# Routed experts of a decoder layer: full tiles taken in pairs, the up product in fp32r passes

## What was changed

The first 50 tiles are taken as 25 pairs of two full tiles of one expert, 8, 8 and 9 pairs, from the counts after two, three and all four of the four token blocks; 21 single tiles follow, as before. A pair is loaded by one transfer of 256 rows into two neighbouring buffers. Its up product is three fp32r passes of 256 columns for each of four chunks (high by high, low by high, high by low), for which ScalarE and VectorE write the high and low parts of the weights and rows. The down product is left in fp32. A TensorE step of the pairs holds the transposes of pair p, `up_pair` of p-1 and `down_pair` of p-2. There are four tables in place of two. Token scatters between the result scatters come one after each even tile, over 24 tiles instead of 16.

```diff
@@ -24,10 +24,13 @@
 FC = FF // P
 FILL_TILES = 2 * NT + E
 SLOT_TILES = FILL_TILES - 1
-EARLY = 24
+PAIRS = (8, 16, 25)
+MATES = PAIRS[-1]
+ALONE = SLOT_TILES - 2 * MATES
+ENTRIES = MATES + ALONE
+NP = 4
...
-    wst = prob[:, 0:2, :]
+    wst = [a[:, :, :].rearrange("p a b -> p (a b)") for a in (decay, cmat)]
+    wst_hi, wst_lo = ([w[:, 4 * q:4 * q + 4, :].rearrange("p a b -> p (a b)") for q in range(2)] for w in (wq_hi, wq_lo))
+    xp_hi, xp_lo = ([w[1][:, q * 2 * P:(q + 1) * 2 * P] for q in range(2)] for w in (xT_hi, xT_lo))
...
+    hTp = prob[:, :, :].rearrange("p (q b) (c a d) -> p q b c a d", q=2, c=2, a=2)
...
-        def load_slots(t, n):
-            row = sp.value_load(toffi[0:1, bass.ds(t, 1)], min_val=0, max_val=E * REG + (SLOT_TILES - 1) * P)
+        def load_pair(p, m):
+            row = sp.value_load(toffi[0:1, bass.ds(p, 1)], min_val=0, max_val=E * REG - 2 * P)
+            both = zbuf[:, 2 * m * ROW:(2 * m + 2) * ROW].rearrange("p (a r) -> p a r", a=2)
+            sp.dma_start(both, slots[bass.ds(row, 2 * P), :].rearrange("(a p) r -> p a r", p=P)).then_inc(ld_xr[2 * m], 16)
+
+        def pair_again(i, m):
+            for n in (2 * m, 2 * m + 1):
+                sp.wait_ge(sc_y[n % 4], 16 * (2 * i - 1 + n // 4))
+            load_pair(i * NP + m, m)
+
+        def pair_loop(lo, hi):
+            with sp.Fori(lo, hi) as i:
+                for m in range(NP):
+                    pair_again(i, m)
+
+        def load_alone(t):
+            n = t % NX
+            sp.wait_ge(sc_y[n % 4], 16 * (2 * (t // NX) - 1 + n // 4))
+            row = sp.value_load(toffi[0:1, t - MATES:t - MATES + 1], min_val=0, max_val=E * REG + (SLOT_TILES - 1) * P)
             sp.dma_start(xr[n][:, :], slots[bass.ds(row, P), :]).then_inc(ld_xr[n], 16)
-        def slot_loop(lo, hi):
-            with sp.Fori(lo, hi) as i:
-                for n in range(NX):
-                    sp.wait_ge(sc_y[n % 4], 16 * (2 * i - 1 + n // 4))
-                    load_slots(i * NX + n, n)
 
         sp.wait_ge(s["toff_ok"], 1)
         for b in range(NR // 2):
             sp.wait_ge(scat[b], 16 * 2 * RT)
-        for n in range(NX):
-            load_slots(n, n)
+        for m in range(NP):
+            load_pair(m, m)
         sp.wait_ge(s["cnt_ok"], 1)
         for e in range(E):
             row = sp.value_load(padi[0:1, e:e + 1], min_val=0, max_val=E * REG - P)
             sp.dma_start(slots[bass.ds(row, P), :], slots[E * REG + e * P:E * REG + e * P + P, :]).then_inc(s["st_pad"], 16)
-        slot_loop(1, EARLY // NX)
-
+        pair_loop(1, PAIRS[0] // NP)
         sp.wait_ge(s["toff_ok"], 2)
+        sp.wait_ge(scat[NR - 2], 16 * 2 * RT)
+        pair_loop(PAIRS[0] // NP, PAIRS[1] // NP)
+        sp.wait_ge(s["toff_ok"], 3)
+        sp.wait_ge(scat[NR - 1], 16 * 2 * RT)
+        pair_loop(PAIRS[1] // NP, MATES // NP)
+        pair_again(MATES // NP, 0)
+        sp.wait_ge(s["toff_ok"], 4)
         sp.wait_ge(s["st_pad"], 16 * E)
-        for b in range(NR // 2, NR):
-            sp.wait_ge(scat[b], 16 * 2 * RT)
-        slot_loop(EARLY // NX, SLOT_TILES // NX)
-        for n in range(SLOT_TILES % NX):
-            sp.wait_ge(sc_y[n % 4], 16 * (2 * (SLOT_TILES // NX) - 1 + n // 4))
-            load_slots(SLOT_TILES - SLOT_TILES % NX + n, n)
+        for t in range(2 * MATES, SLOT_TILES):
+            load_alone(t)
...
-        for t in range(2 * NX):
+        for t in range(3 * NX):
             rows_out(t, t % NX)
-            if t % 3 < 2 and IN_LOOP + t - t // 3 < 2 * NT:
-                scatter(IN_LOOP + t - t // 3)
-        with pool.Fori(2, SLOT_TILES // NX) as i:
+            if t % 2 == 0 and IN_LOOP + t // 2 < 2 * NT:
+                scatter(IN_LOOP + t // 2)
+        with pool.Fori(3, SLOT_TILES // NX) as i:
...
-        with act.Fori(0, SLOT_TILES // 2) as i:
-            for n in range(2):
-                gelu(2 * i + n, n)
-        if SLOT_TILES % 2:
-            gelu(SLOT_TILES - 1, 0)
+
+        def w_high(p, q):
+            e = act.value_load(texpi[0:1, bass.ds(p, 1)], min_val=0, max_val=E - 1)
+            if not (isinstance(p, int) and p < 2):
+                act.wait_ge(s["up_ps"], 2 * p - 2)
+            act.activation(wst_hi[q], wup[:, bass.ds(e * FF, FF)], ACT.Copy).then_inc(s["wq_ok"], 1)
+
+        def rows_high(p, q):
+            act.wait_ge(s["xr_ps"], 2 * p + 2)
+            act.activation(xp_hi[q], bank[q][:, 0:2 * P], ACT.Copy).then_inc(s["xhi_ok"], 1)
+
+        def gelu_pair(p, q):
+            for b in range(2):
+                act.wait_ge(s["up_ps"], 2 * p + b + 1)
+                act.activation(prob[:, 2 * q + b, :], bank[2 + b][:, :], ACT.Gelu).then_inc(s["hT_ok"], 1)
+
+        def pair_step(p, q, more=True):
+            rows_high(p, q)
+            if not (isinstance(p, int) and p == 0):
+                gelu_pair(p - 1, 1 - q)
+                if more:
+                    w_high(p + 1, 1 - q)
+        act.wait_ge(s["ld_wup"], 16)
+        act.wait_ge(s["toff_ok"], 3)
+        w_high(0, 0)
+        w_high(1, 1)
+        for p in range(NP):
+            pair_step(p, p % 2)
+        with act.Fori(1, MATES // NP) as i:
+            for m in range(NP):
+                pair_step(NP * i + m, m % 2)
+        pair_step(MATES - 1, (MATES - 1) % 2, more=False)
+        gelu_pair(MATES - 1, (MATES - 1) % 2)
+        for t in range(2 * MATES, SLOT_TILES):
+            gelu(t, t % 2)
...
+        def turn_pair(p, m, i):
+            pe.wait_ge(ld_xr[2 * m], 16 * (i + 1))
+            for a in range(2):
+                if a == 0 and not (isinstance(p, int) and p < 2):
+                    pe.wait_ge(s["xrT_ok"], 2 * p - 2)
+                pe.transpose(bank[m % 2][:, a * P:(a + 1) * P], xr[2 * m + a][:, 0:D], ident[:, :]).then_inc(s["xr_ps"], 1)
+
+        def up_pair(p, q):
+            pe.wait_ge(s["wst_ok"], 2 * p + 2)
+            pe.wait_ge(s["xrT_ok"], 2 * p + 2)
+            for c in range(FC):
+                b, k = c // 2, slice(c * P, (c + 1) * P)
+                if c % 2 == 0 and not (isinstance(p, int) and p == 0):
+                    pe.wait_ge(s["hT_ok"], 2 * p - 1 + b)
+                u = bank[2 + b][:, (c % 2) * 2 * P:(c % 2 + 1) * 2 * P]
+                mm(u, wst_hi[q][:, k], xp_hi[q], start=True, stop=False)
+                mm(u, wst_lo[q][:, k], xp_hi[q], start=False, stop=False)
+                m = mm(u, wst_hi[q][:, k], xp_lo[q], start=False, stop=True)
+                if c % 2 == 1:
+                    m.then_inc(s["up_ps"], 1)
+
+        def down_pair(p, q):
+            e = expert(p)
+            pe.wait_ge(s["hT_ok"], 2 * p + 2)
+            for a in range(2):
+                if not (isinstance(p, int) and p == 0):
+                    pe.wait_ge(s["y_ok"], 2 * p + a - 1)
+                for c in range(FC):
+                    m = mm(bank[6 + a][:, 0:D], hTp[:, q, c // 2, c % 2, a, :],
+                           wdn[:, bass.ds(e * (FC * D) + c * D, D)], start=(c == 0), stop=(c == FC - 1))
+                m.then_inc(s["y_ps"], 1)
+
+        def pair_step(p, m, i):
+            if not (isinstance(p, int) and p < 2):
+                turn_pair(p, m, i)
+            if not (isinstance(p, int) and p < 1):
+                up_pair(p - 1, (m - 1) % 2)
+            if not (isinstance(p, int) and p < 2):
+                down_pair(p - 2, m % 2)
...
-        turn(0, 0, 0)
-        turn(1, 1, 0)
-        pe.wait_ge(s["ld_wup"], 16)
+        turn_pair(0, 0, 0)
+        turn_pair(1, 1, 0)
         pe.wait_ge(s["ld_wdn"], 16)
-        for t in range(NX):
-            step(t, t, 0, hi=t >= 2)
-        with pe.Fori(1, EARLY // NX) as i:
-            for n in range(NX):
-                step(i * NX + n, n, i)
-        pe.wait_ge(s["toff_ok"], 2)
-        with pe.Fori(EARLY // NX, SLOT_TILES // NX) as i:
-            for n in range(NX):
-                step(i * NX + n, n, i)
-        for t in range(SLOT_TILES - SLOT_TILES % NX, SLOT_TILES + 2):
-            step(t, t, t // NX, hi=t < SLOT_TILES)
+        for p in range(NP):
+            pair_step(p, p, 0)
+        with pe.Fori(1, PAIRS[0] // NP) as i:
+            for m in range(NP):
+                pair_step(i * NP + m, m, i)
+        pe.wait_ge(s["toff_ok"], 3)
+        with pe.Fori(PAIRS[0] // NP, MATES // NP) as i:
+            for m in range(NP):
+                pair_step(i * NP + m, m, i)
+        pair_step(MATES - 1, (MATES - 1) % NP, MATES // NP)
+        pe.wait_ge(s["toff_ok"], 4)
+        first = 2 * MATES
+        pe.wait_ge(s["xrT_ok"], first)
+        def loads(t):
+            return t // NX if t % 2 == 0 else (t - first) // NX
+        turn(first, first, loads(first))
+        up_pair(MATES - 1, (MATES - 1) % 2)
+        down_pair(MATES - 2, (MATES - 2) % 2)
+        turn(first + 1, first + 1, loads(first + 1))
+        up(first, first)
+        down_pair(MATES - 1, (MATES - 1) % 2)
+        for t in range(first + 2, SLOT_TILES):
+            turn(t, t, loads(t))
+            up(t - 1, t - 1)
```

(150 more changed lines are left out.)

## The computation

```python
x = layernorm(x + attention(x)); x = layernorm(x + mlstm(x, ctx)); x = layernorm(x + ffn(x))
# ffn, for 64 x 64 tokens of D = 128 (F = 512, 8 routed experts, K = 2)
def expert(x, w_up, w_down):
    return gelu(x @ w_up, exact) @ w_down
probs = softmax(x @ router_w)
top_p, top_i = top_k(probs, 2)
gates = einsum('bsk,bske->bse', top_p, one_hot(top_i, 8))
routed = sum over e of gates[..., e:e+1] * expert(x, routed_up[e], routed_down[e])
ffn = expert(x, shared_up[0], shared_down[0]) + routed + x
```

## The kernel as it stood

| what | value |
|---|---|
| median of 3 runs | 477.16 us (475.72 to 478.21) |
| profiled execution, its own time | 475.44 us |
| its span | 473.3 us |
| granted TensorE clock, mean | 0.988 |
| PE busy | 452.4 us (96%) |
| PEld busy | 383.7 us (81%) |
| DVE busy | 309.6 us (65%) |
| ACT busy | 278.1 us (59%) |
| POOL busy | 184.1 us (39%) |
| L1807 DVE gated copy, 128x128, x71 | mean 350 ns |
| L894 ACT Gelu, 128x512, x71 | mean 597 ns |
| L1801 DVE copy of weights, 128x512, x71 | mean 430 ns |

### One profiled run, no edit

How to read it: one execution, slowest core, us unless ns; L and a number is a source line. 1 busy time by engine, 2 the same in 40 slices (tenths; PEclk the granted TensorE clock), 3 DMA queues, 4 the chain that set the end, 5 groups by cost and what they waited for, 6 DMA issues and landing times.

```text
span 473.3 us, 15314 instructions
## 1 busy us (share of the span) xinstructions
PE 452.4 (96%) x5214; PEld 383.7 (81%) x5215; DVE 309.6 (65%) x1002; ACT 278.1 (59%) x624; POOL 184.1 (39%) x209
## 2 busy tenths in 40 slices
PE   8999999999988999899989999999999999999984
PEld 7688888888877767676768999999999999999631
DVE  5578888888888578888967385354544444445156
ACT  4678777867685989978779754132332322333236
POOL 5522022016200111117476655477755555555300
PEclk9999999999999999997999999999999999999999
DMA  5342314900000052112121213323222222222186
GB/s 146 90 127 54 103 53 118 231 3 2 3 25 23 25 196 58 41 46 64 53 68 58 69 41 87 78 75 87 84 81 67 65 64 66 68 62 63 66 294 208
DMA packets 47880, 37.98 MB, mean 80 GB/s; under 512 B 5457, under 2 KB 41185, under 8 KB 47825
## 3 DMA queue, kind: packets, MB, share of 16 engines
q1 hardware_dynamic: 43072, 28.10, 21.6%
q0 software_dynamic: 4320, 8.92, 5.3%
q10 hardware_dynamic: 432, 0.20, 0.2%
HBM read 19.30 MB, written 16.34 MB: 75 GB/s over the span
## 4 chain that ended last, share of the span: by engine, by line
PE 68%; DVE 16%; ACT 7%; issue 4%; DMA 3%; DVEq 1%; SPq 0%; POOL 0%; ACTq 0%; POOLq 0%
PE bank L1323 14%; PE bank L1333 14%; PE bank L1283 6%; PE bank L1160 2%; PE bank L1180 2%; DVE negmax L1454 2%; DVE prob L1451 2%; PE bank L1007 2%; PE bank L954 2%; PE bank L1163 2%; PE bank L956 2%; PE bank L955 2%; PE bank L997 2%; DVE tkr L1445 2%; PE pair L1315 2%
## 5 line engine op out<-in xcount | busy, mean ns | idle before, releaser
L894 ACT ACTIVATE prob<-bank 128x512 f32<-128x512 f32 x71 | 42.4, 597 | 105.1 <-PE bank L1323 105.1
L574 POOL DMA_INDIRECT routed<-zbuf x71 | 72.9, 1027 | 56.3 <-DVE zbuf L1807 47.5
L1333 PE MATMUL bank<-wdn,prob 128*128 x568 | 78.0, 280 | 0.1
L1323 PE MATMUL bank<-cT,prob 128*128 128x128 f32 x568 | 76.4, 278 | 0.5 <-DVE cT L1794 0.4
L1323 PEld LDWEIGHTS bank<-cT,prob 128*128 128x128 f32 x568 | 68.9, 192 | 2.7 <-DVE prob L1801 1.2
L1333 PEld LDWEIGHTS bank<-wdn,prob 128*128 128x128 f32 x568 | 68.9, 191 | 1.1 <-issue 0.3
L1801 DVE COPY prob<-wup 128x512 f32 x71 | 30.6, 430 | 45.7 <-issue 25.5
L1807 DVE TENSOR_SCALAR zbuf<-bank,zbuf 128x128 f32<-128x128 f32 x71 | 24.9, 350 | 28.5 <-PE bank L1333 27.4
L471 POOL DMA_INDIRECT slots<-zbuf,slot x32 | 31.2, 974 | 18.2 <-PE bank L1283 5.1
L471 POOL DMA_INDIRECT slots<-tkr,slot x32 | 31.7, 992 | 14.7 <-issue 5.2
L461 POOL TENSOR_TENSOR hlw<-hst,lnw 128x512 f32<-128x512 f32 x8 | 10.2, 1275 | 61.5 <-ACT hst L784 61.5
(11 more groups left out here) (281 smaller groups left out, 1008.0 us busy)
## 6 DMA issues: line engine op xcount, KB each, us to landing
slots<-x2T SPq DMA_DIRECT2D x8, 585.0 KB, 5.1
zbuf<-slots SPq DMA_DIRECT2D x71, 65.0 KB, 1.9
tkr<-in_x SPq DMA_DIRECT2D x8, 256.0 KB, 3.1
cs<-in_ctx SPq DMA_DIRECT2D x8, 256.0 KB, 2.8
wup<-in_L_ffn_routed_up SPq DMA_DIRECT2D x1, 2048.0 KB, 8.4
zbuf<-tkr SPq DMA_DIRECT2D x8, 256.0 KB
wup<-routed SPq DMA_DIRECT2D x8, 256.0 KB, 3.5
wdn<-routed SPq DMA_DIRECT2D x8, 256.0 KB, 4.3
```

The lines of the kernel that those rows point to most:

```text
L574: pool.indirect_dma_start(routed, bass.IndirectOffsetOnAxis(ap=xr[n][:, :].bitcast(I32)[:, DEST:DEST + 1], axis=0), yr[n % 4][:, :], None) ...
L894: act.activation(hT[:, n % 2, :], bank[2 + n % 2][:, :], ACT.Gelu).then_inc(s["hT_ok"], 1)
L1323: m = mm(bank[2 + n % 2][:, c * P:(c + 1) * P], wst[:, n % 2, c * P:(c + 1) * P], xrT[:, n % 2, :], start=True, stop=True)
L1333: m = mm(bank[6 + n % 2][:, 0:D], hT[:, n % 2, c * P:(c + 1) * P], wdn[:, bass.ds(e * (FC * D) + c * D, D)], start=(c == 0), stop=(c == FC ...
```

## Timing with the edit

Run time went up by 13.5%.

The changed kernel takes 540.56 us (median; 536.16 to 542.46) against 475.85 us: a ratio of 1.1345, 95% interval 1.1312 to 1.1379. The prediction was 506 us, slower by 29; the measured change is +65 us.

What follows compares the result with a forecast made beforehand. The prediction took the late refill of four pair buffers to bound the expert pairs: 14 us unwaited, six pairs of steps at 12, four and a half at 10.7, 40 single, 4 filling, 178 against 141; trimmed to +29, 506 us, between 488 and 523.

Steps and rivals of the forecast that it cites:

- The way back: Routed experts, last down to reloaded rows: gated copy, issue, GpSimd, landing and reload, 6.7 us, about 7.3 with the second mate queued.
- Work of a step: TensorE in the routed experts: two downs, two transposes and twelve fp32r passes, 3.4 us a pair against 3.8.
- A forecast from the passes alone: Routed experts: scatter and reload return inside one 3.4 us step, pairs stay bound by TensorE, 467 us; chance of faster 0.10.
- The wait: Expert pairs waiting for refilled row buffers: two steps cost 10.7 us, 12 in the first pairs with a token scatter between.
- the sum: Two steps of expert pairs: one step of 3.4 us plus 7.3 until the reload lands, 10.7 us.
- The step behind a wait: Expert pairs on TensorE: a step following a wait takes 3.4 us, like any other pair step.
- The trim: Expert stage total: lowered to +29 us, since some latencies may overlap.
- Ahead of the stage: Kernel before the expert stage: no later start was forecast, zero us.
- sum of the forecast's terms: Whole expert stage: steps without wait, waiting steps, single tiles and filling add to 178 us, against 141 before.

## Review

### Why the direction was right and the size was less than half

The main cause of the slowdown is the ring of four pair buffers. A pair's rows are held until both of its results are scattered to DRAM, since the scatter reads its destinations from them. Pair p is finished in step p+2, and pair p+4 needs the buffer at the start of step p+4. The way back from the end of the first mate's half of the down product (a mate is one of the two tiles of a pair) to those transposes took 9.8 us (367.7 to 377.5 us in the trace) and, once no token scatter stood between the mates' scatters, 8.4 us (437.0 to 445.4). Against it stand, at the full clock, only the second mate's half (0.9 us) and one step of 3.4 us; about 5.5 and 4.1 us remain, in which TensorE idled. With eight pair buffers and everything else of the change the kernel took 470.05 us; with the same eight buffers and the load tied to pair p-4 again it took 540.21 us; the changed kernel takes 540.56 us and the kernel before 475.85 us.

Point by point:

- *Work of a step: 3.4 us forecast for a pair in place of 3.8.* Right. With the waits gone a step measured 3.43 us, and the kernel was 1.6% faster than the one before, 7 us, near the 9 us that 0.37 us a pair make over 25 pairs. A forecast from the passes alone would have come out at this time; the one that came true in the changed kernel had to follow the buffer.
- *The wait: two steps forecast at 10.7 us, at 12 us with token scatters in between.* Right in kind and nearly in size, the size partly by luck. TensorE idled eleven times, 3.7 to 5.6 us each, 53.1 us in all. With TensorE kept busy in the waits the period late in the stage, at the full clock, was 11.3 us against the 10.7 of the sum. The forecast added 1.03 us on GpSimd and 2.21 to landing, but the time to landing starts with the scatter instruction and not behind it (in the kernel before the last scatter starts at 444.84 and lands 2.21 us later; in the changed one 0.96 us on GpSimd and 2.25 to landing both start at 371.91), so that GpSimd's time is in the sum twice. In its place stood what the sum had too small: the first mate's scatter, 1.7 us from its start to the start of the second's (438.27 to 439.99), and 0.9 us on the sync queue between landing and load (442.24 to 443.11). From the end of the pair's last down product the way back was 7.5 us (8.4 less the 0.9 of the second half), where 7.3 had been forecast.
- *The step behind a wait was priced at 3.4 us like the others.* This is the term that was missed. After TensorE had stood idle for about 4 to 5 us its granted clock was at 1.2 GHz for part or all of the next step: 0.52 in the stretch from 362.6 to 368.9 us, with fp32r passes of 0.21 us in place of 0.12. The eleven such steps took 4.8 to 6.3 us, 23 us more than eleven of 3.44. With products of no use in ten of the eleven waits the kernel took 524.49 us, 16 us less, while doing more. In the same run the step behind the one wait left unfilled took 5.58 us at a clock of 0.59. Not the whole 23 comes back: that step and two behind filled waits with 2.0 us of idle time were still slow, by 5.6 us together. The way back had no part in the gain: late in the stage it was 8.4 us in the changed kernel and in this run.
- *The trim.* The terms added up to +37 us and the forecast went to +29, on the thought that some latencies may overlap. The 1.03 us on GpSimd did overlap with the landing, but the links left out took its place, and the rest is one chain, each link released by the one before it. So the 8 us should have stayed in.
- *Ahead of the stage.* The expert stage began 3.7 us later than before, which the prediction left at zero. In the three runs with other buffers or added products it began 2 to 3 us later. The delay is there before VectorE reaches the first changed table (269 us). It came up between 229 and 245 us: one of VectorE's instructions starts at 229.5 us before and at 229.1 after, a later one at 245.5 and at 249.2. From 229 to 241 us the granted clock was 1.00 before and 0.50 after, and the same four products took 1.07 us in place of 0.60 (before, then after):

```profile
236.02 0.60 PE L1160 MATMUL bank<-qblk,cT 128*64 128x256 f32 x4
...
238.76 1.07 PE L1210 MATMUL bank<-qblk,cT 128*64 128x256 f32 x4
```

So in this trace the 3.7 us go with the lower clock as well. In the other three runs the shift came up elsewhere, and whether the change brings it about stays open.

Together: 475.9 + 37 (sum of the forecast's terms) + 23 (clock) + 3.7 (later start) = 539.6 us, against 540.56 measured. The 35 us between the forecast of 506 us and the measurement are these 23 and 3.7 and the 8 that were trimmed. The stage itself closes too: 25 steps of 3.44 (86), 21 single tiles of 1.9 to 2.0 (41), 53 idle, 23 at the lower clock and 1 for the first split of rows make 204 us, measured 204.4.

Two sections of the Trainium skill bear on this. "TensorE: Matmul & The Clock Gate", section "HAM oscillation — how this bites in real kernels", describes a matmul kernel whose compute for a tile is shorter than the DMA wait for the next, so that TensorE is throttled again in every tile and each tile starts cold. This trace agrees on the cold start: eleven waits, and a slow step behind each, 4.8 to 6.3 us against 3.44. Here it came although the work between two waits, 8 to 10 us, is longer than the wait. "DMA: Bandwidth & Descriptors", section "Anatomy of one DMA — SWDGE (gpsimd) path", says that a fixed cost of about 2 us is mostly completion latency, above all for a write to HBM. The size agrees: 2.25 us from the start of GpSimd's instruction to the landing of a scatter of 64 KB. Of these 1.3 lie behind the end of the instruction's own 0.96 us; no run here divides them further.

### What to carry to other kernels

When two tiles are joined into one step, count the ring again in steps and in microseconds: from the last reader of a buffer (here a scatter that reads its indices from it) to the next use, against the sum of every link of the way back. Eight tiles had five steps of 1.9 us; four pairs of the same eight tiles have one of 3.4 us, against 8 to 10 us of way back. When the links are read from a trace, look at where each one starts, so that none is counted twice. And price a recurring wait of TensorE with the slow step that follows it: here each idle of 3.7 to 5.6 us cost another 2 us.

### What the runs showed of the hardware that was not expected

Products that nobody reads, put into ten of the eleven waits, made the kernel 16 us faster, by holding the granted clock at 1.00 in the later waits (mean over the kernel 0.923 without them, 0.980 with them). And a short idle can be followed by the lower clock too: with the products in place TensorE idled 2.0 us before the steps at 346.2 and 373.2 us, and these took 5.1 and 5.2 us at a granted clock of 0.67, while the steps behind idles of 1.9 to 2.2 us at 319.1, 360.5 and 387.6 us took 3.5 to 3.7 us. What sets the two kinds apart is open.
